# Sums of 8-bit weight blocks formed on 16-bit pairs, and rows masked one slot further ahead

### What does this kernel compute?

```python
def _dequantize(qweight, scale, zero_point):
    ...
    v0 = p[:, :, 0] & 63
    v1 = p[:, :, 0] >> 6 & 63
    v2 = p[:, :, 1] & 63
    v3 = p[:, :, 2] & 63
    unpacked = jnp.stack([v0, v1, v2, v3], axis=2).reshape(N, groups * 4)
    return (unpacked.astype(jnp.float32) - zero_point) * scale
...
w = _dequantize(qweight, weight_scale, weight_zero_point)
return jnp.einsum('bsk,nk->bsn', x, w) + bias
```

### What does the change do?

Two bytes of `qi` are read as one int16, so that a sum has 512 elements a row in place of 1024. For the sums, two values of at most 63 add without a carry. For the differences, 64 is added to both bytes (64 * 257) so that neither goes below zero, and ScalarE takes the 64 off with a bias as it makes `qf`. In the loop of the first pair, `q_bits` works for slot t + 5 in place of t + 4, with the first two rows masked together at the start.

```diff
+QOFF = 64
...
-                nc.scalar.activation(qf[:, x % QF, :], qi[:, p, kk, :], ACT.Copy).then_inc(s_qf, 1)
+                if p in QMADE and QMADE[p][3]:
+                    if first and kk == 0 and p == min(m for m in QMADE if QMADE[m][3]):
+                        act.wait_ge(s_qo, 1)
+                    nc.scalar.activation(qf[:, x % QF, :], qi[:, p, kk, :], ACT.Identity, bias=q_off[:, 0:1]).then_inc(s_qf, 1)
+                else:
+                    nc.scalar.activation(qf[:, x % QF, :], qi[:, p, kk, :], ACT.Copy).then_inc(s_qf, 1)
...
+            v.memset(q_off[:], float(-QOFF)).then_inc(s_qo, 1)
...
-                v.tensor_tensor(qi[:, to, kk, :], qi[:, a, kk, :], qi[:, b, kk, :],
-                                ALU.subtract if minus else ALU.add).then_inc(s_qm, 1)
+                made, one, other = (qi[:, m, kk, :].bitcast(I16) for m in (to, a, b))
+                if minus:
+                    v.scalar_tensor_tensor(made, one, float(QOFF * 257), other, ALU.add, ALU.subtract).then_inc(s_qm, 1)
+                else:
+                    v.tensor_tensor(made, one, other, ALU.add).then_inc(s_qm, 1)
...
-                    if first and 0 <= t + 4 < 4 * HK:
-                        q_bits(t + 4)
+                    if first:
+                        for r in ((0, 1) if t == lo else (t + 5,)):
+                            if r < 4 * HK:
+                                q_bits(r)
                     if first and (t + 4) // HK in QMADE:
                         q_make(t + 4)
```

More of the change, by code:

```diff
@@ L31 @@
 I32 = mybir.dt.int32
+I16 = mybir.dt.int16
 I8 = mybir.dt.int8
@@ L142, in build @@
         yturn = sb(top, "yturn", [P, B], F32)
+        q_off = sb(top, "q_offset", [P, 1], F32)
         st01 = ExitStack()
@@ L307, in build @@
         s_qm = sem("q_operand_made")
+        s_qo = sem("q_offset_ready")
         s_qf = sem("q_ready")
```

### Where does the old version spend its time?

The page is one execution under the profiler, slowest core; times in us unless marked ns, Lnnn a source line. Parts: engine busy times, 40 slices in busy tenths (PEclk is TensorE's granted clock), DMA queues, the critical chain, the costliest instruction groups (busy, mean ns, idle before and its releaser), DMA issues. The chain is left out here.

```text
span 2071.3 us, 37802 instructions
## 1 busy us (share of the span) xinstructions
PE 1874.7 (91%) x10784; PEld 1488.2 (72%) x10785; DVE 1445.8 (70%) x1935; ACT 1350.2 (65%) x1835; POOL 964.6 (47%) x941
## 2 busy tenths in 40 slices
PE   3467888999999999999999699789999899999996
PEld 1146666878887788878888587577887788778875
DVE  4446565888888888888888668887377636763677
ACT  1055566888888888888888553545565566556654
POOL 4236645665656555475555276525042413241335
PEclk9689999999999999999999899999999999999998
DMA  7966654844547555574445587558456745775575
GB/s 255 323 217 212 219 185 162 221 149 154 160 148 202 156 152 155 171 199 140 141 146 162 163 282 240 188 166 265 138 185 209 248 149 181 233 229 158 176 239 188
DMA packets 228985, 397.12 MB, mean 192 GB/s; under 512 B 26497, under 2 KB 104705, under 8 KB 226306
## 3 DMA queue, kind: packets, MB, share of 16 engines
q1 hardware_dynamic: 102000, 198.38, 31.4%
q0 software_dynamic: 48384, 152.87, 22.3%
q10 hardware_dynamic: 78482, 44.48, 7.2%
HBM read 285.52 MB, written 110.12 MB: 191 GB/s over the span
## 5 line engine op out<-in xcount | busy, mean ns | idle before, releaser
L938 PE MATMUL psum<-yh,qf 128*128 128x512 f32 x1792 | 710.4, 396 | 51.1 <-DVE yl L1406 25.3
L940 PE MATMUL psum<-yl,qf 128*128 128x512 f32 x1792 | 705.5, 394 | 0.0
L938 PEld LDWEIGHTS psum<-yh,qf 128*128 128x128 f32 x1792 | 341.5, 191 | 137.9 <-issue 32.5
L714 POOL TENSOR_TENSOR x1r<-x1r,zero_part 128x512 f32<-128x512 f32 x128 | 200.3, 1565 | 480.0 <-ACT zero_part L1145 370.2
L1105 ACT ACTIVATE qf<-qi 128x1024 fp32r<-128x1024 int8 x224 | 238.7, 1066 | 278.2 <-PE psum L940 169.0
L940 PEld LDWEIGHTS psum<-yl,qf 128*128 128x128 f32 x1792 | 341.6, 191 | 69.7
L820 PE MATMUL psum<-act_h,dwt 128*128 128x512 f32 x1024 | 346.3, 419 | 2.6 <-DVE act_l L1292 2.6
L1292 DVE TENSOR_TENSOR act_l<-act_raw,act_h 128x1024 fp32r<-128x1024 f32 x256 | 318.4, 1244 | 26.5 <-ACT act_raw L1007 26.5
L1005 ACT ACTIVATE act_h<-psum 128x1024 fp32r<-128x1024 f32 x256 | 265.2, 1036 | 17.7 <-PE psum L799 17.5
L1007 ACT ACTIVATE act_raw<-psum 128x1024 f32<-128x1024 f32 x256 | 267.0, 1043 | 0.0
L597 POOL DMA_INDIRECT x_rows<-xt,step_x_idx x128 | 143.8, 1124 | 242.9 <-DVE xt L1350 221.3
(11 more groups left out here) (105 smaller groups left out, 2907.5 us busy)
## 6 DMA issues: line engine op xcount, KB each, us to landing
y_raw_a<-y_rows SPq DMA_DIRECT2D x288, 256.0 KB, 4.4
xch<-xT SPq DMA_DIRECT2D x64, 512.0 KB, 3.7
x1r<-x_rows SPq DMA_DIRECT2D x128, 256.0 KB, 4.7
out<-out_rows POOLq DMA_DIRECT2D x128, 256.0 KB, 4.2
y_rows<-y_turned ACTq DMA_DIRECT2D x120, 256.0 KB, 2.6
y_raw_b<-y_rows SPq DMA_DIRECT2D x96, 256.0 KB, 4.5
gw<-g_parts SPq DMA_DIRECT2D x48, 256.0 KB, 5.4
g_parts<-gpart ACTq DMA_DIRECT2D x24, 256.0 KB
```

The source lines that it names most:

```text
L714: nc.gpsimd.tensor_tensor(x1r[:, n % 4, :], x1r[:, n % 4, :], zt[:, n % 2, :], ALU.add).then_inc(s_xz, 1)
L938: nc.tensor.matmul(psum[:, n, :], qf[:, x % QF, n * P:(n + 1) * P], yh[:, x % 4, :], start=first_mm, stop=False, skip_group_check=True)
L940: mm = nc.tensor.matmul(psum[:, n, :], qf[:, x % QF, n * P:(n + 1) * P], yl[:, x % 4, :], start=False, stop=kk == HK - 1, skip_group_check ...
```

### What were the times without the change?

| what | value |
|---|---|
| time, median of 3 runs | 2075.06 us (2074.98 to 2075.99) |
| the profiled execution's own time | 2073.03 us |
| its span in the profile | 2071.3 us |
| TensorE matmul busy | 1874.7 us (91%) |
| VectorE busy | 1445.8 us (70%) |
| ScalarE busy | 1350.2 us (65%) |
| GpSimd busy | 964.6 us (47%) |

### What happened to the run time?

The edit saved 1.0% of the run time.

The changed kernel took 2054.79 us (median of 5 runs, 2052.98 to 2063.3) against 2075.06 us before (5 runs, 2074.58 to 2085.68): 20.3 us less, a ratio of 0.9898 with a 95% interval of 0.987 to 0.9926. The spans of the two profiles differ by 18.2 us (2071.3 and 2053.1).

The account below looks back on a forecast made before the run. The first pair's slow stretch was taken as set by VectorE and the loop through ScalarE and GpSimd back to it. Gains of 8 and 4 us less 3 us made 9 us: 2066 us, range 2055 to 2077 us.

Parts of the forecast that it names:

- Where it would act: Only the first of the dense stage's four pairs gains, between 1270 and 1375 us; sums before 1270 us give nothing.
- the sums, put at 8 us: Slow stretch of the first pair: 16-bit sums take 0.7 us, some 0.5 us less per slot, 8 us over 16 slots.
- Masking each row one slot further ahead, put at 4 us: Last five or so masking slots of the slow stretch: at least the mask's 0.76 us leaves the sum's path, 4 us.
- less 3 us at the start: Start of the first pair: VectorE's wait for a gathered row (3.85 us) comes before an earlier Y row's split, costing 3 us.
- The way to slower: First slots: late rows hold TensorE two or three times 3.6 us, slow stretch stays; near 2080 us, chance of slower 0.10.
- ScalarE's offset, put at next to nothing: ScalarE, first pair: the offset costs it next to nothing, and ScalarE is not full.

### Why was the prediction wrong, and where it was right?

The forecast was 2066 us, with a range from 2055 to 2077; the kernel took 2054.79 us, 0.2 us below that range: the gain was 20.3 us, over twice the 9 us that were forecast. The main cause of the outcome is the shorter sum in the in-order work of VectorE: a sum of 1.22 us became one of 0.41 us (additions) or 0.68 us (differences), and with this half of the change alone the first pair went from 242.7 to 226.1 us, and the kernel took 2057.49 us, a ratio of 0.9901 to the 2075.7 us of the kernel before in the same session.

**Where it would act: right.** The first pair is worked in seven products, of which 1 to 4 mask rows of Q, and 2 and 4 to 7 sum them. It was said that only the first pair gains, and there in the stretch from about 1270 us on, set by VectorE and the loop through ScalarE and GpSimd. The first pair became 17.2 us shorter; products 1 to 3 took 32.0, 29.3 and 29.0 us both before and with the sums alone, so sums beside a full TensorE gave nothing, as was said.

**The step that failed: the sums, put at 8 us, brought 16.6 us by themselves.** The 8 us were 16 slots times 0.5 us, from an estimate of 0.7 us for 512 16-bit integers that was taken from a sum of 512 32-bit elements (0.69 us). The 16 sums for products 4 and 5 are additions, and these took 0.41 us: 0.81 us less each, 13 us in 16. The Trainium skill has in "VectorE: DVE Perf Modes", the perf-mode tier table, that a tensor_tensor in SBUF runs at 2x on bf16 and at 1x on fp32. The trace shows such a gap for 16-bit integers: 0.41 us for 512 of them against 0.68 us for 512 32-bit elements. A 16-bit operation that subtracts with an offset took 0.68 us. In the traces the 16 sums took 24.9 us before (the sum of their rows, some of them held by GpSimd) and 11.0 us with the sums alone; the two products became shorter by 6.7 and 8.2 us, 14.9 in all. The time of a sum thus went into the products about one for one. A further 1.9 us came from product 7, where differences are made (33.3 to 31.4), which the forecast had left out.

**What the length of a sum does not explain.** With the whole change, but its additions made to take 0.68 us, which is the length that the forecast assumed, the kernel still took 2057.11 us. Products 4 and 5 together were 3.5 us longer than in the whole change, in one trace each. So about 3.5 of the 8.2 us by which the pair's gain (17.2) went beyond the forecast's 9 hang on that length. Another 1.8 us are product 7. Most of the rest, 2.7 us, lies in products 4 and 5: with sums of 0.68 us and masking ahead these two became 14.7 us shorter, where the forecast had 8 and 4. To which half of the change it belongs is not settled, because the halves do not add up: in the first pair they gained 16.6 and 6.7 us alone and 17.2 together. The 3.1 us of the 20.3 that lie outside the pair have no cause shown.

**Masking each row one slot further ahead, put at 4 us, less 3 us at the start: right on top of the sums, too low alone.** The 4 us were the mask's 0.76 us in five slots. Alone it made the kernel 2070.81 us, a ratio of 0.9973, and the first pair 6.7 us shorter. On top of the sums it took product 4 from 36.9 to 32.1 us, but product 5 came out 1.5 us longer and products 1 and 2 2.8 us longer, so the pair gained 0.6 us (226.1 to 225.5), and the times do not separate the two. The path was not the one forecast. Masking ahead did take away VectorE's wait of 1.14 us for the placing, but mask and split then ran into GpSimd's operations (1.78 for 0.74 us, 1.52 for 0.68 us), and the turn of one slot became only 0.4 us shorter (5.95 to 5.54, and with the short sums 5.13 to 4.74); besides, one masked row fewer fell into product 4.

**The way to slower: did not happen in its size.** It was that late gathered rows hold TensorE at the start while the slow stretch stays as it is. The start lost 2.8 us: 1.3 in product 1, with 2.2 us of idle time behind late rows, and 1.5 in product 2, where TensorE ran without a break at a granted clock of 0.94. The slow stretch did not stay as it was. What is left of it is of another kind: in product 5 the loads of the rows that are added to the output (x1r), 4.6 us each, now stand in the chain, and TensorE is idle for 9.5 us between 1270 and 1375 us where it was idle for 23.1.

**ScalarE's offset, put at next to nothing: right.** The operand took 1.15 us with it and 1.06 without, in products that are no longer for it (product 6 took 31.7 us before and after).

What stays open: why product 5 was 1.5 us shorter with the sums alone than in the whole change, and the small differences of the start; each rests on one trace. In the whole change two of GpSimd's additions in product 5 took 3.30 us, with the sums alone none took over 1.8; why they met VectorE's work at other moments is not shown.

### What carries over to other kernels?

Where an engine works a loop off in strict order and its turn is longer than the bottleneck's, each microsecond taken out of that turn can come back about one for one: here 13.9 us less in the sums made two products 14.9 us shorter without masking ahead, and 11.4 us with it. So size the new instruction in its own form (operation, width, count), since here the addition of 16-bit pairs took 0.41 us, not the 0.69 us of its 32-bit relative. Narrow integers that cannot carry into each other can be summed two at a time in a wider type, and an offset keeps differences above zero if a later engine with idle time takes it off. Before you move an instruction to get rid of a wait, see what the other engine runs at that moment: 1.14 us of waiting came back as two holds, of 1.04 and 0.84 us.

### What did the runs show of the hardware?

- On 512 16-bit pairs a tensor_tensor addition took 0.41 us and a scalar_tensor_tensor 0.68 us, whether it subtracted with an offset or added with zero. 32-bit additions of 512 elements took 0.68 us, and the 8-bit sum of 1024 elements 1.22 us.
- Four kinds of VectorE operation were held where they began while GpSimd was in an addition or a placing: the 8-bit sum took 2.29 for 1.22 us, the 16-bit sum 1.47 to 1.52 for 0.41, the mask 1.78 for 0.74, the split 1.52 for 0.68. They ended after GpSimd's operation had: by 1.08 us, 0.28, and 0.56 and 0.55. The sum that began at 1278.40, ahead of GpSimd's placing at 1278.54, took its 0.41 us. The Trainium skill says in "SBUF — State Buffer", section "Who interferes with whom", that a VectorE instruction with two SBUF inputs contends with a GpSimd instruction that reads SBUF, that one in a 2-port mode contends with GpSimd too, and that whoever issues first gets the shared ports while the other blocks. The trace agrees with that for these four.
- The recorded order does not tell it in every case: before the change, a combination (part) that began at 1281.78, ahead of an addition at 1282.11, took 2.21 us all the same, and GpSimd was issuing a gather as it began.
- GpSimd is held too: its addition to x1r takes 1.3 to 1.4 us alone, and 4.1, 3.56 or 3.30 us where it began together with a sum of 1.21, 0.68 or 0.41 us that three more VectorE operations followed.
- TensorE's matmuls came 0.43 us apart (1.2 GHz) in place of 0.23 for some 3 us after it had idled 2.17 us ahead of product 2 in the changed kernel; in the run with slower additions it idled 1.76 us at the same place and the clock did not fall.
